# Delta spread to the four partition groups through DRAM instead of by on-chip copies

## What was changed

Delta of a direction is first stored in a DRAM scratch tensor (one DMA of 128 partitions x 2 KB). When that has landed, four DMAs of 256 KB each bring all four slices to one partition group. There is one semaphore for each direction instead of one for each slice, so ScalarE waits for all four loads before the first exponential. The stores of both directions are issued together as soon as delta is made; the loads of direction 1 keep their place in the queue, behind the C rows. ScalarE may overwrite `delta` once the stores have landed.

```diff
+    delta_all = nc.dram_tensor("delta_scratch", [2, P, TOK], F32).ap()
...
+            def store_delta(m, d):
+                sp.wait_ge(delta4_loaded[d], m * 64)
+                sp.sem_inc(deltas_over)
+                sp.dma_start(delta_all[d], delta[:, d, :]).then_inc(delta_stored[d], 16)
+
             def spread_delta(m, d):
-                for h in range(SLICES):
-                    for c in range(SLICES):
-                        sp.dma_start(delta4[32 * c:32 * c + 32, d, h, :],
-                                     delta[32 * h:32 * h + 32, d, :]).then_inc(delta4_loaded[d][h], 16)
+                sp.wait_ge(delta_stored[d], m * 16 + 16)
+                for c in range(SLICES):
+                    sp.dma_start(delta4[32 * c:32 * c + 32, d, :, :],
+                                 delta_all[d].rearrange("(h e) t -> e h t", h=SLICES)).then_inc(delta4_loaded[d], 16)
...
                 sp.wait_ge(delta_made, n0 + 1)
+                sp.sem_inc(deltas_over)
+                for d in range(2):
+                    store_delta(n0, d)
                 for d in range(2):
                     spread_delta(n0, d)
...
                     sp.wait_ge(delta_made, n + 2)
+                    sp.sem_inc(deltas_over)
+                    for d in range(2):
+                        store_delta(n + 1, d)
                     spread_delta(n + 1, 0)
...
             def exps(o, n, d, k):
                 h, nh = k // SLICES, k % SLICES
                 if nh == 0:
-                    act.wait_ge(delta4_loaded[d][h], (n + 1) * 64)
+                    act.wait_ge(delta4_loaded[d], (n + 1) * 64)
...
                 if old:
-                    for h in range(SLICES):
-                        act.wait_ge(delta4_loaded[d][h], m * 64)
+                    act.wait_ge(delta_stored[d], m * 16)
```

More of the change, by code:

```diff
@@ L115, in build @@
         zeros_ready = sem("zeros_ready")
-        delta4_loaded = [[sem(f"delta4_loaded_{d}_{h}") for h in range(SLICES)] for d in range(2)]
+        delta_stored = [sem(f"delta_stored_{d}") for d in range(2)]
+        delta4_loaded = [sem(f"delta4_loaded_{d}") for d in range(2)]
         xin_loaded = sem("xin_loaded")
@@ L131, in build @@
         tiles_over = sem("tiles_over")
+        deltas_over = sem("deltas_over")
         hc_used = sem("hc_used")
```

## The program it belongs to

```python
def mamba(seq, p):
    xz = jnp.einsum('blc,ec->ble', seq, in_w)
    x, z = (xz[..., :di], xz[..., di:])                 # di = 128
    x = silu(causal_conv(x, conv_w, conv_b))
    xdbl = jnp.einsum('bld,ed->ble', x, xp_w)           # dt, Bm, Cm (16 states)
    delta = softplus(jnp.einsum('blr,dr->bld', dt, dt_w) + dt_b)
    # scan over time, state h is (di x 16):
    #   h = exp(delta[..., None] * A) * h + (delta * x)[..., None] * Bm
    #   y = sum over the states of h * Cm
    y = selective_scan(x, delta, -exp(A_log), Bm, Cm, Dp)
    return jnp.einsum('bld,cd->blc', y * silu(z), out_w)

def run_bidir(seq, p):
    return 0.5 * (mamba(seq, p) + flip(mamba(flip(seq, 1), p), 1))
```

## Baseline

| what | value |
|---|---|
| time, median of 3 runs (lowest, highest) | 33284.83 us (33188.29, 33309.5) |
| the profiled execution's own time, its span | 33192.02 us, 33190.4 us |
| busy share: TensorE, VectorE, ScalarE, GpSimd | 77%, 79%, 51%, 67% |
| chain that ended last: TensorE, VectorE, issue, GpSimd, SyncE's queue, DMA | 44%, 27%, 21%, 3%, 2%, 1% |
| of it, the issues of line 311 | 1% |
| ScalarE's exponentials (L636) waiting for delta's copies | 2607.6 us, 780 times, longest 10.0 us |
| the scan (L835) waiting for those exponentials | 166.7 us, 53 times |
| delta's copies: number, size, issue to landing | 16384, 64 KB, 2.0 us |
| C rows broadcast back: number, size, issue to landing | 4096, 256 KB, 4.7 us |
| output tile to DRAM: number, size, issue to landing | 512, 128 KB, 2.3 us |
| DMA engines' busy share, rate | 35.1%, 81 GB/s |
| mean granted clock of TensorE | 0.764 |

### Its profile

The page is one execution under the profiler, slowest core; times in us unless marked ns, Lnnn a source line. Parts: engine busy times, 40 slices in busy tenths (PEclk is TensorE's granted clock), DMA queues, the critical chain, the costliest instruction groups (busy, mean ns, idle before and its releaser), DMA issues.

```text
span 33190.4 us, 1385445 instructions
## 1 busy us (share of the span) xinstructions
PE 25700.7 (77%) x615700; PEld 15313.4 (46%) x615700; DVE 26152.5 (79%) x14889; ACT 16824.2 (51%) x25555; POOL 22115.2 (67%) x9284
## 2 busy tenths in 40 slices
PE   7887777776778867888677886778877788677877
PEld 4444444444444444444444444444444444444444
DVE  6788777887778877788777887778877788777887
ACT  4555445554455544555445554455545555455554
POOL 5677656776567766677666776667766677566775
PEclk7777777777777777777777777777777777777777
DMA  3333433333333333333333333333333333333333
GB/s 76 80 83 78 83 80 80 83 79 82 80 82 81 81 79 81 82 81 80 80 82 82 79 80 79 82 82 80 80 80 83 81 81 79 82 81 80 83 80 80
DMA packets 1631158, 2677.55 MB, mean 81 GB/s; under 512 B 516736, under 2 KB 911504, under 8 KB 1485200
## 3 DMA queue, kind: packets, MB, share of 16 engines
q1 hardware_dynamic: 1625488, 2586.82, 35.1%
HBM read 1343.26 MB, written 167.77 MB: 46 GB/s over the span
## 4 chain that ended last, share of the span: by engine, by line
PE 44%; DVE 27%; issue 21%; POOL 3%; SPq 2%; DMA 1%; DVEq 1%; ACT 0%; POOLq 0%; ACTq 0%
PE pb L473 18%; DVE big L835 15%; PE py L485 7%; PE pre L435 6%; DVE Bm L874 5%; PE pre L428 5%; PE pre L429 3%; POOL big L1040 3%; PE pt L439 2%; DVE tmp L856 2%; DVE tmp L860 2%; PE pt L444 1%; PE pb L616 1%; DVE du L868 1%; SPq L311 1%
## 5 line engine op out<-in xcount | busy, mean ns | idle before, releaser
L1040 POOL TENSOR_TENSOR big<-big,Cb 128x1024 f32<-128x1024 f32 x8192 | 20172.8, 2469 | 9491.8 <-DVE big L835 9141.8
L835 DVE TENSOR_TENSOR_SCAN big<-big,pb 128x1024 f32<-128x1024 f32 x8192 | 18566.8, 2277 | 5816.4 <-PE pb L473 5643.9
L473 PE MATMUL pb<-Bm,duT 32*32 32x128 f32 x524288 | 11719.3, 319 | 6113.6 <-DVE big L835 4424.1
L473 PEld LDWEIGHTS pb<-Bm,duT 32*32 32x32 f32 x524288 | 9105.3, 120 | 10092.2 <-issue 10026.9
L636 ACT ACTIVATE big<-delta,A_s 128x508 f32<-128x508 f32 x16384 | 10582.6, 706 | 2626.2 <-DMA delta<-delta 2607.6
L485 PE MATMUL py<-big,sum_s 128*32 128x256 f32 x65536 | 4568.5, 426 | 116.1 <-POOL big L1040 116.1
L485 PEld LDWEIGHTS py<-big,sum_s 128*32 128x32 f32 x65536 | 2089.7, 122 | 2997.0 <-POOL big L1040 1108.6
L669 ACT ACTIVATE tmp<-pre,chan_s 128x512 f32<-128x512 f32 x1024 | 703.4, 687 | 3396.1 <-PE pre L435 3378.3
L874 DVE TENSOR_TENSOR Bm<-pt,sum_s 128x2048 f32<-128x2048 f32 x1024 | 2320.3, 2266 | 84.3 <-PE pt L444 84.3
L704 ACT ACTIVATE ostage<-pre 64x512 f32<-64x512 f32 x512 | 302.7, 591 | 3625.0 <-PE pre L500 3625.0
L435 PE MATMUL pre<-u,dt_w 128*128 128x512 f32 x2048 | 2070.5, 1113 | 57.1 <-ACT delta L670 51.4
(11 more groups left out here) (94 smaller groups left out, 15268.4 us busy)
## 6 DMA issues: line engine op xcount, KB each, us to landing
delta<-delta SPq DMA_DIRECT2D x16384, 64.0 KB, 2.0
Cb<-c_scratch SPq DMA_DIRECT2D x4096, 256.0 KB, 4.7
xw<-in_x_dram SPq DMA_DIRECT2D x512, 128.0 KB, 5.6
acc_scratch<-ostage SPq DMA_DIRECT2D x512, 128.0 KB, 2.3
xw<-xT_scratch SPq DMA_DIRECT2D x512, 128.0 KB, 5.7
big<-acc_scratch SPq DMA_DIRECT2D x32, 2048.0 KB, 26.7
xin<-in_x_dram SPq DMA_DIRECT2D x256, 128.0 KB, 5.2
xT_scratch<-xout SPq DMA_DIRECT2D x256, 128.0 KB, 4.8
```

The source lines that it names most:

```text
L473: mm = pe.matmul(to[32 * c:32 * c + 32, :, STEP * k:STEP * k + STEP], duT[r:r + 32, d, k, 32 * h:32 * h + 32], Bm[r:r + 32, d, k, 4 * c:4 ...
L835: dve.tensor_tensor_scan(hid[:, unit % 8, :], a, pb[:, unit % 2].rearrange("p s t -> p (s t)"), 0.0, ALU.mult, ALU.add).then_inc(scan_done, 1)
L1040: pool.tensor_tensor(v, v, Cb[:, d, :, 2 * sp:2 * sp + 2, :].rearrange("p n s t -> p s n t"), ALU.mult).then_inc(mulc_done, 1)
```

## Timing with the edit

The edit cost 0.73% of the run time.

| | kernel before | changed kernel |
|---|---|---|
| time, median (lowest to highest), 4 runs each | 33261.42 us (33188.29 to 33309.5) | 33498.12 us (33471.56 to 33519.47) |
| ratio, 95% interval | | 1.0073 [1.0051, 1.0094] |
| profiled execution: span, mean granted clock | 33190.4 us, 0.764 | 33517.7 us, 0.751 |

In what follows, T is the moment at which delta of a tile has been made (the end of L864, now L877).

What follows compares the result with a forecast made beforehand. Inside a tile, alternating TensorE products and VectorE scans bound the kernel; SyncE's queue and delta's copies bound it only at an image's start. The sum, 33285 - 90, gave a forecast of 33200 us, range 32980 to 33620.

Steps and rivals of the forecast that it cites:

- SyncE's queue getting shorter inside a tile: Inside a tile: SyncE's queue, 11.62 us of issue for a direction, gets shorter, but nothing waits for that.
- The sum: Whole kernel: 33285 - 90, from the saving at the start of eight images, giving a forecast of 33200 us.
- The start of an image: Before the C rows' store: 22.2 us of delta copies become about 9 us, saving 11 to 12 us per image.
- ScalarE's latency: Inside a tile, direction 0: a 7 us delay eats ScalarE's slack, ending 1.5 us short of the path at L444.
- The way I named to a slower kernel: Store and loads 2 to 3 us longer, TensorE waits 0.9 us at L444 per tile: about 33645 us; slower, chance 0.26.
- the wrong theory: Inside a tile: ScalarE gets direction 0's delta 9.9 us after T, before 4.0, and that reaches the path.

## Afterwards

### Why the prediction was wrong

I forecast 33200 us, a gain of 90 us; measured was a loss of about 237 us, 33498.12 against 33261.42 us (ratio 1.0073 [1.0051, 1.0094]).

The main cause of the loss: the loads of delta from DRAM are issued in 1.8 us per megabyte instead of 11.6 us, so both directions of delta and the C broadcast, 3 MB, are in flight together from about 4 to 17 us after delta is made. The 16 DMA engines are then full, and the instructions, nine tenths of them TensorE's, which come over the same engines in packets of 16 KB, come late: 1.37 packets are started between 4 and 16 us, not 1.90. In 409 products of 504 tiles, all within three units, TensorE ran out of instructions for over 1 us, where the kernel before never did in those units; each time it went on about 1.4 us after a packet had landed, and from this timing I conclude that instructions were what it lacked. In the tiles with such a stall the last six units took 24.13 us where the same tiles took 21.54 us before; in the 95 others 20.10 and 20.00 us. With the same loads and nearly the same late start of ScalarE (9.5 us after delta is made, 9.9 in the changed kernel), but the second and third megabyte held back by two waits, the kernel took 32848.84 us, 0.99 [0.9883, 0.9916] of the time of the one before. With a copy of 2 MB that nobody reads added to the kernel before in the same place it took 1.0107 times as long.

This case's trace shows instructions as 5406 packets of 16 KB on a queue of their own, for 1376157 instructions. The Trainium skill, in "Runtime: NRT & Kernel Launch", section "Instruction fetch mechanics", has the same: the instruction memory is refilled in blocks of 16 KiB, 256 instructions. It says that an engine's sequencer drives its own DMA queue to fetch them. It adds that the fetch is hidden, because instructions are dispatched more slowly than they are fetched; the 409 stalls say that this does not always hold.

Point by point:

- Nothing waits, I wrote, for SyncE's queue getting shorter inside a tile. As a reading of the waits this was right, and it was the step that failed all the same. I took the slow issue as harmless and its removal as worth nothing in the tile. In fact the 0.7 us for each 64 KB was a brake: from 4 to 16 us after delta it kept the DMA engines at about 0.4 of their time, where they are now full. The sum had no term for the tile; it was worth +45.3 us per image (from the fourth tile's first scan to the last tile's: 3675.7 us before, 3721.0 after), 363 us of the profiled span's +327. The profile before had two rows that could have warned: 88.56 MB of instruction packets on the same engines, and TensorE's products stopped by "issue", a wait for nothing that the profile shows, for up to 8.2 us at a time.
- The start of an image: I counted 11 to 12 us saved, eight times, about 90 us. GpSimd's first multiplication did come 10.6 us earlier. But ScalarE now waits for all four loads, and the first scan comes 5.1 us later; at the fourth tile 4.0 us are left, 32 us in all. The mechanism was right, its size a third.
- ScalarE's latency: I counted 7 us more and 1.5 us of slack left before TensorE needs the du copy. Measured were 5.9 us more and 3.7 us left in the mean, at least 1.6 in 99 of 100 tiles. With the kernel before made to wait as long, it took 33230.78 us against 33200.13. This step held.
- The way I named to a slower kernel, TensorE waiting for that copy, was not the one it took. The loss was of a size I had inside my range, up to 33620 us, but for another reason.

The loss is the difference of two larger terms. From one scan to the next, units 10 to 15 of a tile grew by 2.12 us in sum, and units 0 to 9 shrank by 1.54. The first is shown: it falls to 0.17 when the burst is spread out. The second is not isolated. With the burst spread out units 0 to 9 are still 1.02 us shorter than before, and with the C broadcast alone put later only 0.23. In part the lower clock has only moved: in the changed kernel the mean granted clock is 0.70 from 20 to 26 us after delta, where it was 0.99, and 0.78 from 28 to 34 us, where it was 0.56. Over the run the time at the lower clock grew by 1086 us, about as much as TensorE's busy time (1125 us). What a stall costs by itself and what the clock costs after it stays unseparated. The gain of the kernel with the burst spread out is hardly the clock's: at the lower clock it spent 15553 us, the kernel before 15638 us. Its cause stays open.

### What to carry to other kernels

Before making transfers fewer and larger, ask what their slow issue was holding back: give every megabyte a window in which it lands, and look at what else uses the DMA engines there, the instructions above all where an engine runs through small instructions fast (64 matmuls of a product here take 1.15 us). A latency that grows on an engine with slack is cheap; a burst can cost an engine that waits for no data at all. If transfers have slack, a wait on later progress is a good brake: here two waits turned a loss of 0.7% into a gain of 1.0%.

### What the runs showed of the hardware

- TensorE can stop in mid-stream, without a branch: in the changed kernel, with the DMA engines at 107% of their time by the count of packets started, it stood for 1.91 us after the 24th of 64 equal matmuls, and went on, as in 9 of 10 such stalls, 1.24 to 1.62 us after an instruction packet had landed. The profile puts this down as "issue".
- Full DMA engines are not needed for it. With the burst spread out 166 stalls remained in unit 13, where the DMA engines had been busy for 0.48 (median) of the 10 us before. And in every kernel here 104 stalls stand after the second matmul of a tile's first product, always in the same tiles, those that TensorE enters by jumping back in the loop over an image's rows; the like loop over its columns has none.
- The number of stalls alone does not set the time. In the changed kernel with the burst spread out there were still 470 such stalls over the whole run (170 before, 552 changed), yet it was the fastest.
- A store of 32 KB that took 1.7 us to land takes 5.2 us (median) in the changed kernel, since it queues behind delta's loads; the output tile's store went from 2.3 to 7.6 us. Nothing on the path waited for either inside a tile.
- The waits view gives the scan 510.8 us of waiting for the exponentials of the changed kernel (166.7 before). In the 257 of these 268 waits that lie behind an image's first tile, the exponentials that the scan reads had ended 11 us or more before it, so there it waited for TensorE's products; the row alone would have spoken for the wrong theory.
